# A graph layer and a two-of-eight expert layer on one core: weights of the overflow units requested two units ahead, and the unit loop in two parts

**Trace summary.** One profiled execution on the slowest core, in us unless ns is written; L12 is line 12 of the kernel. 1 busy time (PEld: TensorE's weight loads), 2 busy tenths in 40 slices (PEclk: granted clock), 3 DMA queues, 4 the chain that ended last, 5 costly groups with the idle time before them and its releaser, 6 DMA issues.

```text
span 420.2 us, 9657 instructions
## 1 busy us (share of the span) xinstructions
PE 375.6 (89%) x2942; PEld 365.3 (87%) x2942; DVE 290.1 (69%) x770; ACT 230.6 (55%) x519; POOL 114.5 (27%) x119
## 2 busy tenths in 40 slices
PE   0499899999999989899999999999999999697850
PEld 0377799999999989899999999999999999597850
DVE  4677877888888978996876766666666765645640
ACT  1233543544445557736866776666666775466540
POOL 4000000435454434413333322223333324021120
PEclk9999999999999999999999999999999999759565
DMA  8850155757566274384695756756675644566520
GB/s 260 340 202 0 44 182 204 247 185 257 168 244 234 96 239 141 100 253 82 164 263 136 194 144 178 175 138 150 149 183 130 177 114 77 200 219 179 171 63 5
DMA packets 36701, 70.26 MB, mean 167 GB/s; under 512 B 6080, under 2 KB 26944, under 8 KB 34624
## 3 DMA queue, kind: packets, MB, share of 16 engines
q1 hardware_dynamic: 29952, 61.45, 45.9%
q0 software_dynamic: 6720, 8.46, 11.4%
HBM read 54.02 MB, written 16.40 MB: 168 GB/s over the span
## 4 chain that ended last, share of the span: by engine, by line
PE 74%; DVE 10%; DMA 6%; ACT 3%; issue 3%; SPq 1%; POOL 0%; ACTq 0%; DVEq 0%; POOLq 0%
PE bank L1034 29%; PE both L1068 7%; PE both L1171 7%; PE both L1070 7%; PE both L1069 6%; PE both L1173 6%; PE both L1172 6%; DMA w_raw<-w 3%; DVE split L914 2%; DMA y_c<-ws_t 2%; PE bank L1113 2%; PE bank L1087 1%; DMA zg<-rows 1%; DVE h_lo L942 1%; DVE split L716 1%
## 5 line engine op out<-in xcount | busy, mean ns | idle before, releaser
L459 POOL DMA_INDIRECT out<-y_c,kept x36 | 59.2, 1644 | 109.0 <-issue 80.1
L1171 PE MATMUL both<-split,h_hi 128*128 128x256 f32 x288 | 85.0, 295 | 0.8 <-DVE h_lo L942 0.6
L578 ACT ACTIVATE h_raw<-bank,b_sb 128x256 f32<-128x256 f32 (+1 forms) x160 | 67.0, 462 | 31.5 <-PE bank L1034 29.4
L1172 PE MATMUL both<-split,h_hi 128*128 128x256 f32 x288 | 82.4, 286 | 0.0
L1173 PE MATMUL both<-split,h_lo 128*128 128x256 f32 x288 | 82.4, 286 | 0.0
L433 POOL DMA_INDIRECT rows<-zr,slot_i x32 | 45.2, 1412 | 120.3 <-DVE slot_i L783 115.4
L1068 PE MATMUL both<-split 128*128 128x258 f32 x256 | 76.2, 297 | 1.4 <-DVE self_sb L709 1.4
L1034 PE MATMUL bank<-zt,split 128*128 128x256 f32 (+1 forms) x480 | 68.1, 309 | 9.5 <-DVE split L914 7.8
L1034 PEld LDWEIGHTS bank<-zt,split 128*128 128x128 f32 x480 | 66.9, 217 | 10.0 <-issue 8.3
L1070 PE MATMUL both<-split 128*128 128x258 f32 x256 | 72.2, 282 | 0.0
L1069 PE MATMUL both<-split 128*128 128x256 f32 x256 | 72.0, 281 | 0.0
(11 more groups left out here) (154 smaller groups left out, 525.8 us busy)
## 6 DMA issues: line engine op xcount, KB each, us to landing
w_raw<-w SPq DMA_DIRECT2D x52, 512.0 KB, 5.4
adj_raw<-adj_t SPq DMA_DIRECT2D x16, 1024.0 KB, 5.1
rows<-zeros SPq DMA_DIRECT2D x10, 520.0 KB, 4.6
zg<-rows SPq DMA_DIRECT2D x18, 260.0 KB, 4.1
x_sb<-x SPq DMA_DIRECT2D x4, 512.0 KB, 5.9
out<-x SPq DMA_DIRECT2D x16, 128.0 KB, 1.7
b_sb<-b SPq DMA_DIRECT2D x13, 128.0 KB, 3.3
out<-y_c,kept POOLq DMA_INDIRECT x36, 4.0
```

What stands on the lines that cost most here:

```text
L459: pool.indirect_dma_start(out, Rows(kept[:, b, j:j + 1], 0), y_c[:, b, j, :], None, bounds_check=N - 1, oob_is_err=False, compute_op=ALU.a ...
L578: act.activation(h_raw[:, q % 2, c * SLOT:c * SLOT + n], source, ACT.Relu, bias=bias).then_inc(hid_relu, 1)
L1171: pe.matmul(o, h_hi[:, c, t], w_hi[:, d], start=(c == 0), stop=False, skip_group_check=True)
L1172: pe.matmul(o, h_hi[:, c, t], w_lo[:, d], start=False, stop=False, skip_group_check=True)
```

**Old kernel.**

| | us |
|---|---|
| median of 3 runs | 422.39 |
| lowest, highest | 421.44, 422.97 |
| the profiled execution | 421.99 |
| its span, first to last instruction | 420.2 |
| TensorE busy | 375.6 (89%) |
| VectorE busy | 290.1 (69%) |
| ScalarE busy | 230.6 (55%) |
| POOL busy | 114.5 (27%) |

**Computes.**

```python
h = layernorm(x)
deg = sum(adj, axis=1) + 1e-05
x = x + relu((adj / deg) @ h @ W_neigh.T + b_neigh + h @ W_self.T + b_self)

z = layernorm(x)
top_p, top_i = top_k(softmax(z @ Wg + bg), 2)       # 2 of 8 experts for each token
combine = zeros(T, 8).at[arange(T)[:, None], top_i].add(top_p / sum(top_p))
for e in range(8):                                  # 256 -> 1024 -> 256
    y[e] = relu(z @ W1[e] + b1[e]) @ W2[e] + b2[e]
x = x + sum_e combine[:, e] * y[e]
```

**Modification.** Four edits. SP requests a unit's weights two units ahead, and none for a unit after the last turn; unit 1's are requested in the last fixed iteration. In a slot that splits four chunks, chunks 0 and 1 both stand ahead of the ReLU groups, on ScalarE and VectorE. The loop over the turns is written twice on every engine (`each_turn`): one over the first `SOON` = 3 turns, and one over the rest behind a single `If(turns > SOON)`. SP checks the weights' semaphores at the end in two steps.

```diff
--- before.py
+++ after.py
@@ -46,6 +46,7 @@
     MORE = (N + SLOT - MAIN) // P
     OVER = max(min(e * MORE, (TOPK * N + EARLY * SLOT - e * MAIN + e * (P - 1)) // P) for e in range(1, E + 1))
     TURNS = (OVER + 1) // 2
+    SOON = 3
     NS = 2 * TURNS + 2
     RING = 4
     RW = D + 4
@@ -232,6 +233,16 @@
             eng.wait_ge(table_ready, 1)
             return eng.value_load(turns_i[0:1, 0:1], min_val=0, max_val=TURNS)
 
+        def each_turn(eng, turns, turn):
+
+            with eng.Fori(0, SOON) as k:
+                with eng.If(k < turns):
+                    turn(k)
+            with eng.If(turns > SOON):
+                with eng.Fori(SOON, TURNS) as k:
+                    with eng.If(k < turns):
+                        turn(k)
+
         with nc.Block() as block:
 
             @block.sync
@@ -349,9 +360,8 @@
                     load_biases((e + 1) % 2, e + 1 if e + 1 < E else expert(0))
                     for f in [e + 1] if e + 1 < E else range(EARLY):
                         fill_after(f)
-                    coming = e + 2 if e + 2 < E else expert(0) if e + 2 == E else None
-                    if coming is not None:
-                        load_weights(0, e + 2, coming)
+                    coming = e + 2 if e + 2 < E else expert(e + 2 - E)
+                    load_weights(0, e + 2, coming)
                     sp.wait_ge(fill_out, 16 * (e if e + 1 < E else E))
                     rows_free(2 * e)
                     if e + 1 < E:
@@ -359,31 +369,45 @@
                     else:
                         load_rows(0, first_row(0))
                     for c in (1, 2):
-                        if coming is not None:
-                            load_weights(c, e + 2, coming)
+                        load_weights(c, e + 2, coming)
                     rows_free(2 * e + 1)
                     if e + 1 < E:
                         main_rows(2 * e + 3)
                     else:
                         load_rows(1, first_row(1))
-                    if coming is not None:
-                        load_weights(3, e + 2, coming)
-                with sp.Fori(0, TURNS) as k:
-                    with sp.If(k < turns):
-                        for b in range(2):
-                            u = 2 * k + b
-                            coming = expert(u + 1)
-                            load_weights(0, u + E + 1, coming)
-                            hold(y_biased, u + FIXED)
-                            load_biases(1 - b, coming)
+                    load_weights(3, e + 2, coming)
+
+                def turn(k):
+                    for b in range(2):
+                        u = 2 * k + b
+                        hold(y_biased, u + FIXED)
+                        load_biases(1 - b, expert(u + 1))
+                        if b == 0:
+                            coming = expert(u + 2)
+                            load_weights(0, u + E + 2, coming)
+                            load_weights(1, u + E + 2, coming)
                             rows_free(u + FIXED)
                             load_rows(b, first_row(u + 2), P)
-                            for c in range(1, 4):
-                                load_weights(c, u + E + 1, coming)
+                            load_weights(2, u + E + 2, coming)
+                            load_weights(3, u + E + 2, coming)
+                        else:
+                            with sp.If(k + 1 < turns):
+                                coming = expert(u + 2)
+                                for c in range(2):
+                                    load_weights(c, u + E + 2, coming)
+                            rows_free(u + FIXED)
+                            load_rows(b, first_row(u + 2), P)
+                            with sp.If(k + 1 < turns):
+                                coming = expert(u + 2)
+                                for c in range(2, 4):
+                                    load_weights(c, u + E + 2, coming)
+
+                each_turn(sp, turns, turn)
                 hold(y_added[0], 32 * turns + 16 * FIXED)
                 hold(y_added[1], 16 * FIXED)
 
                 for c in range(4):
+                    hold(w_in[c], 16 * (E + 2))
                     hold(w_in[c], 32 * turns + 16 * (E + 1))
                 for b in range(2):
                     hold(b_in[b], 32 * turns + 16 * (E + 2 - 2 * b))
@@ -466,11 +490,13 @@
                     if s == FIXED - 1:
                         turns = turns_of(pool)
                     add(s, s % 2, (s + 1) // 2 + 1, past[:, s + 1:s + 2, :] if s < FIXED - 1 else past_u[:, 0:1, :])
-                with pool.Fori(0, TURNS) as k:
-                    with pool.If(k < turns):
-                        for b in range(2):
-                            u = 2 * k + b
-                            add(u + FIXED, b, k + b + FIXED // 2 + 1, past_u[:, bass.ds(u + 1, 1), :], 1)
+
+                def turn(k):
+                    for b in range(2):
+                        u = 2 * k + b
+                        add(u + FIXED, b, k + b + FIXED // 2 + 1, past_u[:, bass.ds(u + 1, 1), :], 1)
+
+                each_turn(pool, turns, turn)
 
             @block.scalar
             def _(act):
@@ -584,14 +610,14 @@
                     drop(s, b, rows_n, n)
                     act.wait_ge(b_in[v], 32 * biases_n)
                     act.wait_ge(y_ps, s)
-                    for c in chunks[0:1]:
+                    for c in chunks[0:len(chunks) // 2]:
                         high_w(1 - v, c, weights_n)
                     for q in range(NQ):
                         relu(s, q, v, n)
                         if q == 1 and (n == SLOT or b > 0):
                             results(s - 1, 1 - b, n // P)
                     high_z(s + 1, n)
-                    for c in chunks[1:]:
+                    for c in chunks[len(chunks) // 2:]:
                         high_w(1 - v, c, weights_n)
 
                 def results(s, b, m):
@@ -646,11 +672,13 @@
                     pair(k)
                 results(FIXED - 1, 1, 2)
                 turns = turns_of(act)
-                with act.Fori(0, TURNS) as k:
-                    with act.If(k < turns):
-                        for b in range(2):
-                            slot(2 * k + b + FIXED, b, b, k + FIXED // 2 + 1, k + E // 2 + 1, (0, 1, 2, 3), 2 * k + b + E + 2, P)
-                        results(2 * k + FIXED + 1, 1, 1)
+
+                def turn(k):
+                    for b in range(2):
+                        slot(2 * k + b + FIXED, b, b, k + FIXED // 2 + 1, k + E // 2 + 1, (0, 1, 2, 3), 2 * k + b + E + 2, P)
+                    results(2 * k + FIXED + 1, 1, 1)
+
+                each_turn(act, turns, turn)
 
             @block.vector
             def _(dve):
@@ -952,12 +980,12 @@
                 def slot(s, b, v, chunks, w, expert, n=SLOT):
 
                     coefs(s, b, expert, n)
-                    for c in chunks[0:1]:
+                    for c in chunks[0:len(chunks) // 2]:
                         low_w(1 - v, c, w)
                     for q in range(NQ):
                         hidden(s, q, n)
                     low_z(s + 1, n)
-                    for c in chunks[1:3]:
+                    for c in chunks[1:] if len(chunks) == 2 else chunks[2:3]:
                         low_w(1 - v, c, w)
                     if isinstance(s, int) and s == 1:
                         units()
@@ -1010,10 +1038,12 @@
                 with dve.Fori(1, E // 2) as k:
                     pair(k)
                 turns = turns_of(dve)
-                with dve.Fori(0, TURNS) as k:
-                    with dve.If(k < turns):
-                        for b in range(2):
-                            slot(2 * k + b + FIXED, b, b, (0, 1, 2, 3), 2 * k + b + E + 1, tab_f[:, 0, bass.ds(2 * k + b, 1)], P)
+
+                def turn(k):
+                    for b in range(2):
+                        slot(2 * k + b + FIXED, b, b, (0, 1, 2, 3), 2 * k + b + E + 1, tab_f[:, 0, bass.ds(2 * k + b, 1)], P)
+
+                each_turn(dve, turns, turn)
 
             @block.tensor
             def _(pe):
@@ -1231,10 +1261,12 @@
                 with pe.Fori(1, E // 2) as k:
                     pair(k)
                 turns = turns_of(pe)
-                with pe.Fori(0, TURNS) as k:
-                    with pe.If(k < turns):
-                        for b in range(2):
-                            slot(2 * k + b + FIXED, b, b, 2 * k + b + E, k + b + FIXED // 2 + 1, P)
+
+                def turn(k):
+                    for b in range(2):
+                        slot(2 * k + b + FIXED, b, b, 2 * k + b + E, k + b + FIXED // 2 + 1, P)
+
+                each_turn(pe, turns, turn)
 
 
 # ---- launch: one core; the host lays the arrays out as the DMAs read them ----
```

**Effect.** New time over old: 0.9499, so faster.

| | before | after |
|---|---|---|
| median of 4 runs, us | 422.68 | 401.2 |
| lowest, highest | 421.44, 424.04 | 400.51, 403.28 |
| the profiled execution | 421.99 | 400.85 |
| its span | 420.2 | 399.1 |
| granted clock, mean | 0.952 | 0.990 |

The changed kernel takes 0.9499 of the time, 95% interval [0.9453, 0.9546]: faster, 0.4 us from the 400.8 forecast.

The account below looks back on a forecast made before the run. Weight-transfer latency, then the clock, was taken to bound the unit stage, with POOL's empty turns in the tail. Span 420.2 less 16.0 less 5.6 is 398.6; with 1.8 outside and 0.4 to the median, 400.8 us; range 397 to 403.5 (0.62).

Parts of the forecast that it names:

- The unit stage: Four 128-row units after the fixed slots: last bias add starts at 389.0 in place of 405.04, 16.0 us less.
- The gap of 0.7 us: In a unit, after the first layer: TensorE waits 0.7 us for VectorE, whose steps take 6.2 us against 5.5.
- unit 2's scatter-add stays hidden: Near the end: unit 2's scatter-add lands, in 4.0 us, before the last goes out; rows are scaled about 5 us earlier.
- The loads, just in time: Weight requests two units ahead: chunk 0 goes out by 6 us, lands only just in time; wait taken as zero.
- the upper bound: Wait for late weights: at most 1.5 us a unit, 0.7 from the longest landing and as much for SP.
- The order: Chunks 0 and 1 ahead of the ReLU groups: one split more, 1.13 us on VectorE; hidden in fixed slot 3.
- The tail: POOL after the last scatter-add: without most empty turns, the drain starts at scatter-add's end, 5.6 us less.
- The rival that ties the drain to the last scatter-add: POOL's closing drain ends a fixed time after the last scatter-add, so nothing is saved there: 406.4 us, chance 0.14.
- The clock: TensorE in all four units: counted at 1.00, since an earlier gap of 1.64 us left it there.
- The rival of a fall in one unit: Clock at 0.50 in one unit costs 5.5 us more, 406.3 us; chance 0.11 for one or two units.
- The 0.3% that the text took as measurable: Whole kernel: about 0.3% (1.3 us) is what a measurement can tell from no change.
- The "better" case: Units: VectorE hides fully and TensorE alone sets a unit, 8.7 us; ends 3.2 us earlier, 397.6 us.

Follow-up runs that it names:

- experiment 2: Kernel before with only the weight requests made as in the change, single loops and old order of splits: 406.97 us, ratio 0.9632.
- experiment 5: The changed kernel run again unedited, on another chip: 402.21 us, ratio 0.9522 to the kernel before.
- experiment 6: Changed kernel with the old order of splits, chunk 0 ahead of the ReLU groups and 1 to 3 behind: 403.49 us, ratio 0.9552.
- experiment 8: Changed kernel with chunk 1's split moved between ReLU groups 1 and 2: 399.0 us, ratio 0.9452.
- experiment 11: Changed kernel without requests and splits for the turn that does not come, and chunk 1's split between ReLU groups 1 and 2: 397.49 us, ratio 0.9417.
- experiment 4: Changed kernel with POOL's loop over the turns back in one part, other engines in two: 407.42 us, ratio 0.9641.
- experiment 9: Changed kernel with SP requesting the biases between chunks 2 and 3, no longer ahead of chunk 0: 401.04 us, ratio 0.9495.
- experiment 10: Changed kernel with chunks 0 and 1 requested behind the row load, still two units ahead: 403.35 us, ratio 0.9555.
- experiment 1: Kernel before with only the loop over the turns in two parts on every engine: 417.39 us, ratio 0.9879.
- experiment 7: Changed kernel without weight requests in unit 2 and splits in unit 3 for the turn that does not come: 400.63 us, ratio 0.9479.

**Why the prediction was right.**

**The unit stage, 16.0 us forecast.** Measured: 15.5 for the last bias add (405.04 to 389.50); unit 0 began at 350.38, 0.5 later than the 349.86 taken over from the earlier trace rows, and from there on it is 16.1. Unit lengths were forecast as 9.84 and three of 9.4, and came as 9.68, 9.39, 9.70 and 9.46. The gap of 0.7 us, worked out from VectorE's steps, came as 0.52 to 0.92. In units 1 and 3 those steps took what was forecast: TensorE resumes 6.23 and 6.25 us after the unit's start, for 6.2. In unit 2 it is 6.68, since VectorE's coefficients first wait for ScalarE's exponential, which stands behind the scaling of the previous turn's last rows:

```profile
372.32 0.22 DVE L955 SCALAR_TENSOR_TENSOR num<-zg,tab_f,ex 128x1 f32<-128x1 f32 x1 [0.38 <-ACT ex L595]
```

The same 0.38 stands in the earlier trace rows, and the sum left it out. Experiment 2 shows that the loads alone give 15.5. That unit 2's scatter-add stays hidden held with half a microsecond to spare: POOL goes on behind its landing at 390.25, and the last rows are scaled at 390.70. Unit 0's later start isn't the change's: the first expert's first matmul was already 0.54 late (154.65 against 154.11), ahead of every edited step. In the profiled executions that matmul starts anywhere from 153.35 to 157.14 us, and unit 0 follows 195.7 to 195.8 us later in each. So up to 3.8 us of the differences between executions arise in the graph layer, which no experiment touches.

**The loads, just in time.** Chunk 0 was to go out by 6 us into a unit; the requests in units 0 to 2 begin 5.1, 6.1 and 6.6 us in (355.43, 366.19 and 376.05). In the profiled execution ScalarE waits 0.35 and 0.28 us for w_raw in unit 3, and TensorE no longer there than in unit 1 (0.54 and 0.52). So zero held, with no margin, as the text had it, and in part by luck. ScalarE came to the next split 0.8, 2.5 and 0.9 us into units 1 to 3 (360.82, 371.96 and 380.08), in two of them earlier than the 2 to 3 us of the text. It was not held up further only because the chunk asked for at 376.05 had landed by 380.43, in 4.4 us, short of the median of 5.9. The same kernel waited 1.51 us in experiment 5. That is the size of the upper bound, but by another way: one landing of 7.46 us, beyond the 6.6 that the bound took as the longest.

**The order.** Taken into the unit's length as one split more ahead of group 0, and at nothing in fixed slot 3, where it cost nothing: the 0.5 us by which the trace runs late stays the same from the first expert to unit 0. In the units, ScalarE's timeline shows the two splits in one go ahead of unit 0's groups.

```profile
352.71 2.01 ACT L585 ACTIVATE split<-w_raw 128x1024 fp32r<-128x1024 f32 x2
354.62 0.86 ACT L604 ACTIVATE h_raw<-bank,b_sb 128x128 f32<-128x128 f32 x3
```

Against the old order the times show neither gain nor loss (experiment 6; the gaps are 2.84 against 2.87 us). A third place, between the groups, measured better than the new order (experiments 8 and 11).

**The tail, 5.6 us.** Measured 5.6. The rival that ties the drain to the last scatter-add falls with experiment 4: there it ended 11.2 us after the scatter-add's end (as before), here 5.6, so what precedes the drain is what counts. The cause is POOL's empty turns.

**The clock** was at 1.00 in all four units, as forecast, but the reason given was thin. One gap of 1.64 us that left the clock alone is no assurance: behind shorter ones it fell in experiments 6 and 9. So 1.00 in all four units was partly luck too. By the Trainium skill's "TensorE: Matmul & The Clock Gate", section "A second HAM failure mode: psum-queue depth-cycling", frequent short idling of TensorE between groups of matmuls made the clock go back and forth in another kernel. The changed kernel's profiled execution, with four gaps of 0.5 to 0.9 us and the clock at 1.00, doesn't show that. Experiments 6, 9 and 10 show a fall, one each, behind a single longer gap, which is not frequent idling. The rival of a fall in one unit was a real one, in kernels close to this one: in experiment 6 a unit took 13.45 us from its first layer on (379.60 to 393.05), 4.8 more than the 8.69 of experiment 2.

**The sum.** Loops 5.05 (experiment 1) and loads 15.5 (experiment 2) make 20.5 of the 21.5 us measured. The last 1.0 may be the order's: the traces place 0.7 at the last bias add (1.60 against 0.89 us behind the last matmul). The times don't tell it from zero. That the forecast came within 0.4 us says little by itself: the executions of the changed kernel run from 400.51 to 404.23. The 0.3% that the text took as measurable was too fine as well: the runs of the kernel before lie between 420.42 and 425.96, and the intervals reach 0.2 to 0.5% to either side. The "better" case, 397.6 with TensorE alone, came only with experiment 11: 397.49.

**What to carry to other kernels.**

Where the clock falls behind each wait for a transfer, price the wait with the slow matmuls after it; here 4 us of waiting cost another 6, and asking for the data one unit earlier took both away. Before a split or a copy is moved ahead of work that others wait for, look up when its data arrives: the same edit cost 13.9 us with late loads and nothing measurable with early ones. Look at what each engine runs after its last real work: empty loop turns ahead of the drain that ends last were paid nearly in full (5.05 us here), those on the other four engines not at all.

**What the runs showed of the hardware.**

- POOL's closing DRAIN ends 5.6 us after the last of POOL's other instructions has ended, loop branches among them: 5.62 long when it came behind branches (before, experiments 2 and 4), 6.46 when it began 0.8 us before the scatter-add's end (after, experiment 1).
- The clock fell behind idle stretches of TensorE of 1.10, 1.52 and 2.43 us (experiments 6, 9 and 10), and not behind others of 1.10, 1.52, 1.64 and 1.94 us (experiments 2 and 7, the kernel before, experiment 5). The length of the gap alone didn't decide.
- A 512 KB weight transfer landed after 4.0 to 6.6 us in the kernel before, and one took 7.46 us in experiment 5 and one 7.61 in experiment 9. Requesting it earlier didn't shorten the longest wait: 1.99 us in experiment 9, 1.51 in experiment 5.
